# Bias rows repeated by DMA and summed on GpSimd in a four-layer graph network, with the loads and all queues in another order

### What does this kernel compute?

```python
h = relu(layernorm(x))            # layer 0: diffusion over 3 hops
e = leaky_relu(sj[:, None, :] + si[:, :, None] + ab)   # from (h @ Wv + bv) @ aw
T = adj * exp(e);  T = T / (sum(T, -1) + 1e-12)
H = sum over k of (Xk @ Wk[k] + bk[k]),  X0 = h, Xk+1 = T @ Xk
x = x + relu(H)
h = relu(layernorm(x))            # layer 1: graph attention
x = x + elu(softmax(where(adj > 0.5, leaky_relu(e'), -9e15)) @ (h @ W))
h = relu(layernorm(x))            # layer 2: three graph convolutions
y = relu(adj @ (h @ W1) + b1);  y = relu(adj @ (y @ W2) + b2)
x = x + adj @ (y @ W3) + b3
h = relu(layernorm(x))            # layer 3: 8 heads of attention
attn = softmax(mask(q @ k.T * scale)) * .33 + .33 * mask(adj) + .33 * exp(-mask(adj))
x = x + (attn @ v) @ Wout + bout
```

### What was edited?

The bias rows are loaded repeated to all 128 partitions (640 KB instead of 5 KB), straight into the tiles where they are used, and GpSimd adds the three hop biases with two additions. The matmuls with ones and VectorE's copies go. The first pair of graphs is the first load; the bias rows follow the third, the masks come after the weight g2. The matmuls on zeros are 13, 3 and 2 instead of 4, 8 and 4. The order of all loads and of the queues of all engines, and the PSUM bank of nearly every tile, are set anew.

```diff
-    WARM_UP = 4
+    WARM_UP = 13
-        b_rows = x4[0:KHOPS, :, :]
-        bk_rows, b3_row, bout_row = sb("bk_rows", [KHOPS, D]), b_rows[0:1, 0, :], b_rows[0:1, 1, :]
+        bk_rows = sb("bk_rows", [P, KHOPS, D])
...
-                sp.dma_start(bk_rows[:, :], l0_bk).then_inc(sem["b_in"], 16)
-                sp.dma_start(b3_row, l2_b3.rearrange("(a n) -> a n", a=1)).then_inc(sem["b_in"], 16)
-                sp.dma_start(bout_row, l3_bout.rearrange("(a n) -> a n", a=1)).then_inc(sem["b_in"], 16)
+                sp.dma_start(bk_rows[:, :, :], l0_bk.rearrange("(a k) n -> a k n", a=1).broadcast_to([P, KHOPS, D])).then_inc(sem["b_in"], 16)
+                sp.dma_start(b3_bc, l2_b3.rearrange("(a n) -> a n", a=1).broadcast_to([P, D])).then_inc(sem["b_in"], 16)
+                sp.dma_start(bout_bc, l3_bout.rearrange("(a n) -> a n", a=1).broadcast_to([P, D])).then_inc(sem["b_in"], 16)
...
-            load_bias_rows()
+            load_x(1)
             load_columns()
-            load_weight("k1")
-            load_x(1)
             load_wv_t()
             load_weight("k2")
+            load_x(2)
+            load_weight("k1")
             load_w1_t()
+            load_weight("k0")
+            load_weight("g1")
+            load_adj(1)
             load_weight("w1")
-            load_weight("k0")
-            load_x(2)
-            load_adj(1)
+            load_x(3)
+            load_bias_rows()
             load_adj_t(1)
-            load_weight("g1")
-            load_x(3)
             load_adj(2)
+            load_weight("wk")
+            load_weight("wq")
+            load_x(4)
+            load_weight("wout")
+            load_weight("wv")
+            load_adj(3)
+            load_x(5)
+            load_adj(4)
             load_weight("g2")
...
+            load_masks()
+            load_adj_t(2)
...
+            def biases():
+                gp.wait_ge(sem["b_in"], 48)
+                gp.tensor_tensor(bsum, bk_rows[:, 0, :], bk_rows[:, 1, :], ALU.add).then_inc(sem["bias_rows"], 1)
+                gp.wait_ge(sem["bias_rows"], 1)
+                gp.tensor_tensor(bsum, bsum, bk_rows[:, 2, :], ALU.add).then_inc(sem["bias_rows"], 2)
...
             power(0, 3)
+            biases()
             power(1, 1)
...
-            def biases():
-                dve.wait_ge(sem["bias_rows"], 1)
-                dve.tensor_copy(bias_rows[:, 0:2, :], bank_of("bias", 1, 0)).then_inc(sem["bias_rows"], 1)
-                dve.tensor_copy(bias_rows[:, 2, :], bank_of("bias", 1, 1)[:, 0:D]).then_inc(sem["bias_rows"], 1)
...
-            biases()
             f_stats0(1)
+            f_apply0(1)
+            attention_bias()
+            low_part("k2", D)
+            attention0_lo()
+            f_h0_lo(1)
+            f_stats0(2)
             low_part("k1", D)
...
-            def biases(**after):
-                free(after)
-                pe.wait_ge(sem["const_set"], 2)
-                pe.wait_ge(sem["b_in"], 48)
-                mm(bank_of("bias", 1, 0)[:, 0:D], ones[:, :], bk_rows[:, :])
-                mm(bank_of("bias", 1, 0)[:, D:2 * D], ones[0:1, :], b3_row)
-                mm(bank_of("bias", 1, 1)[:, 0:D], ones[0:1, :], bout_row).then_inc(sem["bias_rows"], 1)
...
             keep_clock(WARM_UP)
             pe.wait_ge(sem["const_set"], 3)
-            biases()
-            keep_clock(8)
+            attention_constant()
             attention0()
             f_transpose0(1)
-            attention_constant(bias_rows=1)
+            keep_clock(3)
+            f_hop2_hi(1, att0=1, c0=1)
+            f_hop2_lo(1)
             attention1()
-            f_hop2_hi(1, att0=1)
-            f_hop2_lo(1)
+            f_logits0(1)
             f_hop1(1)
-            f_logits0(1, att1_cols=1)
-            f_hop0(1, sup2=1)
-            keep_clock(4)
-            f_trans_T(1, h0_lo=1)
-            f_transpose0(2, bias_rows=1)
+            f_transpose0(2)
+            f_hop0(1, h0_lo=1)
+            f_trans_T(1, sup2=1)
+            keep_clock(2)
             f_agg1(1)
-            f_hop2_hi(2, sup2=1)
+            f_hop2_hi(2, trans=1)
```

More of the change, by code:

```diff
@@ L428, in _ @@
             power(0, 6)
+            masks(1)
             power(1, 4)
+            power(2, 2)
             x2_bias(2)
-            power(2, 2)
-            masks(1)
+            power(3, 1)
             bias(1)
-            power(3, 1)
-            distance(2)
[L436 to L441, removed]
+            masks(2)
+            x2_bias(3)
+            power(2, 3)
+            power(1, 5)
+            power(2, 4)
+            power(0, 7)
+            x3_bias(1)
+            probs(2, 1)
+            distance(2)
             bias(2)
-            power(1, 5)
+            power(1, 6)
+            probs(0, 1)
+            power(3, 2)
             power(0, 8)
-            probs(2, 1)
+            distance(3)
             masks(3)
-            distance(3)
-            probs(0, 1)
+            bias(3)
+            x3_bias(2)
             x2_bias(4)
[L450 to L453, removed]
             power(3, 3)
+            power(2, 5)
             probs(0, 2)
             probs(2, 2)
-            power(2, 5)
-            x2_bias(5)
-            masks(4)
             distance(4)
             power(1, 7)
+            masks(4)
+            x2_bias(5)
             power(2, 6)
+            x3_bias(3)
             probs(2, 3)
-            x3_bias(3)
-            bias(4)
+            power(3, 4)
             probs(0, 3)
             masks(5)
-            power(3, 4)
+            x2_bias(6)
+            bias(4)
+            x3_bias(4)
+            power(3, 5)
             distance(5)
[L470 to L473, removed]
             probs(0, 4)
             probs(2, 4)
+            bias(5)
             power(1, 8)
+            power(2, 7)
+            masks(6)
             distance(6)
-            masks(6)
-            power(2, 7)
             x2_bias(7)
+            x3_bias(5)
             bias(6)
-            x3_bias(5)
+            probs(0, 5)
             probs(2, 5)
-            probs(0, 5)
             power(3, 6)
+            power(2, 8)
+            distance(7)
             x2_bias(8)
[L487 to L490, removed]
             probs(0, 6)
@@ L493, in _ @@
             x3_bias(6)
+            power(3, 7)
+            masks(7)
+            x3_bias(7)
+            bias(7)
+            distance(8)
             masks(8)
-            distance(8)
-            power(3, 7)
-            x3_bias(7)
             power(3, 8)
@@ L734, in _ @@
             f_zt(1)
-            f_h1(3)
+            high_part("g2", D)
             f_agg1(4)
-            f_logits1(2)
-            f_h0(5)
             relu_hi(1, 1)
             relu(1, 1)
+            f_h0(5)
+            f_logits1(2)
+            f_h1(3)
             f_sup2(5)
+            s_sup_a(1)
+            high_part("g3", D)
+            f_exp1(2)
+            relu_hi(2, 1)
             f_row_logit(5)
-            s_sup_a(1)
+            relu(2, 1)
             f_exp0(5)
-            f_exp1(2)
+            f_neg(2)
+            f_wh(3)
             f_h1(4)
-            relu_hi(2, 1)
-            relu(2, 1)
-            f_neg(2)
+            f_logits1(3)
             f_elu(2)
-            f_wh(3)
-            f_logits1(3)
             s_sup_b(1)
+            f_trans_T(5)
             f_exp1(3)
-            f_trans_T(5)
             f_h0(6)
@@ L758, in _ @@
             f_neg(3)
+            f_wh(4)
+            f_elu(3)
+            f_sup2(6)
             f_apply2(2)
-            f_wh(4)
-            f_sup2(6)
-            f_elu(3)
             f_logits1(4)
             s_h3(1)
+            f_zt(2)
+            f_row_logit(6)
+            f_exp0(6)
             f_exp_adj(2)
-            f_row_logit(6)
-            f_zt(2)
-            f_exp0(6)
             f_exp1(4)
@@ L772, in _ @@
             relu(1, 2)
+            f_trans_T(6)
+            f_apply2(3)
+            f_agg1(6)
+            s_v(1)
             f_neg(4)
-            f_apply2(3)
+            f_zt(3)
             f_elu(4)
[L776 to L779, removed]
+            f_h1(5)
+            relu_hi(1, 3)
             s_sup_a(2)
             f_apply2(4)
-            relu_hi(1, 3)
+            s_k_01(1)
+            relu(1, 3)
             f_zt(4)
-            relu(1, 3)
             relu_hi(2, 2)
             relu(2, 2)
[L787 to L790, removed]
+            s_exps(0, 1)
             s_exps(2, 1)
             s_sup_b(2)
-            s_exps(0, 1)
             f_h0(7)
+            s_sup_a(3)
+            s_exps(3, 1)
+            relu_hi(1, 4)
+            s_exps(1, 1)
+            relu(1, 4)
             relu_hi(2, 3)
-            relu_hi(1, 4)
-            relu(1, 4)
-            s_exps(3, 1)
             f_wh(5)
             relu(2, 3)
-            s_exps(1, 1)
             s_sup_a(4)
+            f_exp_adj(3)
             f_sup2(7)
+            f_logits1(5)
             s_h3(2)
+            f_h1(6)
             f_row_logit(7)
-            f_h1(6)
```

(413 more changed lines are left out.)

572 lines of the change are left out of this document (220 added, 352 removed), and 50 rows, old and new, of the table BANK.

### What did one profiled run look like?

The page is one execution under the profiler, slowest core; times in us unless marked ns, Lnnn a source line. Parts: engine busy times, 40 slices in busy tenths (PEclk is TensorE's granted clock), DMA queues, the critical chain, the costliest instruction groups (busy, mean ns, idle before and its releaser), DMA issues.

```text
span 305.0 us, 7287 instructions; the slowest of 8 cores (301.3 to 305.0 us)
## 1 busy us (share of the span) xinstructions
PE 296.2 (97%) x2426; PEld 274.2 (90%) x2426; DVE 237.9 (78%) x889; ACT 193.5 (63%) x630; POOL 88.2 (29%) x114
## 2 busy tenths in 40 slices
PE   8898989999999999999999999999999999999995
PEld 3696979898999999999999999999999999999895
DVE  1549999999997797799889745787897878547984
ACT  2235777477885697568368676584685796428671
POOL 1101112214363181023603420244350535122021
PEclk9999999999999999999999999999999999999999
DMA  4970652101120000010001000100010001010002
GB/s 91 273 239 3 184 91 55 52 3 40 31 53 3 2 18 2 0 56 0 19 0 38 1 2 0 46 9 2 3 35 2 2 0 35 2 38 0 2 0 73
DMA packets 14895, 11.49 MB, mean 38 GB/s; under 512 B 2949, under 2 KB 13962, under 8 KB 14858
## 3 DMA queue, kind: packets, MB, share of 16 engines
q1 hardware_dynamic: 14858, 11.03, 13.2%
HBM read 8.93 MB, written 2.10 MB: 36 GB/s over the span
## 4 chain that ended last, share of the span: by engine, by line
PE 87%; DMA 5%; DVE 4%; ACT 1%; issue 1%; SPq 1%; POOL 0%; DVEq 0%; ACTq 0%
PE ps L1560 78%; PE ps L1863 5%; PE ps L1574 3%; DMA area_a<-l_wqkv 2%; DMA x<-x 2%; DVE stats L958 1%; DVE hn L971 1%; PE ps L1731 1%; PE ps L1670 0%; PE ps L1692 0%; ACT ps L550 0%; DVE h_lo L982 0%; POOL rstd L365 0%; ACT wv_hi L509 0%; DVE edge L1030 0%
## 5 line engine op out<-in xcount | busy, mean ns | idle before, releaser
L679 ACT ACTIVATE area_a<-ps,row_max 128x128 f32<-128x128 f32 x128 | 45.6, 393 | 14.7 <-DVE row_max L1158 14.6
L365 POOL TENSOR_TENSOR rstd<-veps,expo 128x2 f32<-128x2 f32 x32 | 24.4, 765 | 81.6 <-DVE veps L966 81.4
L1158 DVE CUSTOM_DVE_ANT_0 ps<-penalty,ps 128x128 f32<-128x128 f32 x128 | 32.7, 324 | 3.9 <-PE ps L1560 3.8
L679 ACT ACTIVATION_READ_ACCUMULATOR area_a<-ps,row_max 128x1 f32 x128 | 29.7, 232 | 0.0
L407 POOL TENSOR_TENSOR area_a<-area_a,inv_exps 128x512 f32<-128x512 f32 x16 | 17.4, 1090 | 40.2 <-DVE inv_exps L1164 39.9
L1560 PE MATMUL ps<-k_lo,h_hi 128*128 128x256 f32 (+1 forms) x96 | 27.9, 300 | 0.0
L1560 PE MATMUL ps<-k_hi,h_hi 128*128 128x256 f32 (+1 forms) x96 | 27.2, 292 | 0.0
L403 POOL TENSOR_TENSOR x_biased<-x,bias_rows 128x512 f32<-128x512 f32 x8 | 10.5, 1318 | 55.8 <-DVE x L1189 55.5
L958 DVE BATCH_NORM_STATS2 stats<-x 128x6 f32<-128x256 f32 x64 | 23.9, 414 | 2.8 <-DMA x<-x 2.6
L1560 PE MATMUL ps<-k_hi,h_lo 128*128 128x256 f32 (+1 forms) x96 | 25.2, 307 | 0.0
L1175 DVE TENSOR_TENSOR area_b<-ps,bias_T 128x512 f32<-128x512 f32 x32 | 21.2, 685 | 3.7 <-PE ps L1863 3.6
(11 more groups left out here) (168 smaller groups left out, 945.6 us busy)
## 6 DMA issues: line engine op xcount, KB each, us to landing
x<-x SPq DMA_DIRECT2D x8, 256.0 KB, 5.3
out_x<-x SPq DMA_DIRECT2D x8, 256.0 KB, 2.2
area_a<-l_wqkv SPq DMA_DIRECT2D x3, 512.0 KB, 8.8
adj_ij<-adj SPq DMA_DIRECT2D x8, 128.0 KB, 4.3
adj_ji<-adj_t SPq DMA_DIRECT2D x8, 128.0 KB, 3.0
area_b<-l_wk SPq DMA_DIRECT2D x3, 256.0 KB, 7.5
area_c<-l_w SPq DMA_DIRECT2D x2, 256.0 KB, 7.1
area_c<-l_wout SPq DMA_DIRECT2D x1, 512.0 KB, 7.2
```

What stands on the lines that cost most here:

```text
L365: gp.tensor_tensor(rstd[k][n % 2][:, :], veps[k][n % 2][:, :], expo[:, :], ALU.pow).then_inc(sem[f"rstd{k}"], 1)
L679: e = act.activation(half(exps, q)[:, i, :], bank(f"dots{q}", n)[:, i * N:(i + 1) * N], ACT.Exp, bias=half(row_max, q)[:, i:i + 1], scale= ...
L1158: last = dve.tensor_tensor_reduce(out=scores, in0=penalty[n % 2][:, q // 2, :], in1=scores, scale=1.0, scalar=CAP, op0=ALU.add, op1=ALU.mi ...
```

### What were the times without the change?

| | before |
|---|---|
| median of 3 runs | 305.43 us (304.62 to 305.47) |
| the profiled execution: its own time | 306.96 us |
| its span (slowest core, core 1) | 305.0 us; the cores 301.3 to 305.0 |
| TensorE busy | 296.2 us (97%) |
| VectorE busy | 237.9 us (78%) |
| ScalarE busy | 193.5 us (63%) |
| GpSimd busy | 88.2 us (29%) |
| granted clock, mean of core 1 | 0.998 |
| chain that ended last | TensorE 87%, DMA 5%, VectorE 4% |

### What was predicted before the run?

TensorE was taken as the bound, never free from 100 to 200 us, so only an earlier start or fewer holes in the first 60 us could gain: 305.4 - 4.3 + 0.6 = 301.7 us, between 299.4 and 304.6.

### Faster or slower?

Run time went down by 0.53%.

The changed kernel takes 304.17 us (median of 11 runs) against 305.47 us: a ratio of 0.9947, 95% interval 0.9925 to 0.9968. It is faster by 1.6 us by that ratio, where 3.7 us was forecast; the ratio leaves out one execution of the changed kernel that fell into a slower state (314.41 us), and the bare medians are 1.3 us apart. The time lies inside the stated range, near its slow end; the gain is less than half of the forecast.

The account below looks back on a forecast made before the run.

Parts of the forecast that it names:

- x issued first starts the dense part about 4.3 us earlier, near 11.5 us: Kernel start: x lands near 5.0 us instead of 9.65, so dense matmuls start some 4.3 us before the former 15.8.
- The removed bias matmuls and copies bring nothing: Kernel start: three bias matmuls (3.1 us) and two VectorE copies (1.1 us) lay in waiting for x; removal adds nothing.
- The clock rises with the same delay, so it adds no term: Early dense part: 1.2 GHz lasted some 4.7 us into it before; same delay expected after the earlier start, no extra term.
- Given back: 0.6 us, for 2.1 us of transfer and a VectorE that might not follow: Loss: 640 KB of repeated bias rows before adj_t and wk, 2.1 us at 311 GB/s, and nearly full VectorE: 0.6 us.
- The slower side: Before 60 us: late weights and full VectorE grow holes from 3.1 to 8.5 us or more; 306.5 us, chance 0.08.

### Why the forecast of 3.7 us was more than the 1.6 us measured

**The main cause of what was measured.** The new order and the longer row of matmuls on zeros together are worth 5.0 us: with the bias rows shrunk to 5 KB into one partition the kernel took 300.33 us, a ratio to the kernel before of 0.9836. The repeated loading gives 3.4 us of that back: the difference from there to the measured 0.9947, times 305.5 us. It is slow because every partition reads the same row of HBM: with the same 640 KB read from different rows for each of the 128 partitions the ratio was 0.9858, so that some 2.7 of the 3.4 us go with the address; the other 0.7 us are less than the intervals can tell. In the changed kernel the DMA engines moved 35 to 83 GB/s from 14 to 20 us at a busy share of 0.55 to 1.03, and with different rows 250 to 293 GB/s at the same place. The two repeated loads of 128 KB land 3.6 and 3.2 us after the one before them (issue 7.76, 8.77 and 9.38 us, and 9.0, 11.6 and 14.2 us to landing), which is 36 to 41 GB/s.

**x issued first starts the dense part about 4.3 us earlier, near 11.5 us.** Right in kind, too large in size. The dense part is the stretch of matmuls on the k weights. The first statistics of x stand at 3.66 us instead of 9.67 on the slowest core, and the dense matmuls begin at 9.55 there instead of 15.91. Over the eight cores they begin at 9.7 us in the mean, against 14.3 before: 4.6 us earlier. But 1.3 us of this is the clock: with 4 matmuls on zeros instead of 13, and the bias rows of 5 KB, the mean is 11.0 us, 3.3 us earlier than before, and the kernel gained 3.2 us (ratio 0.9896). So the early x with the new queues is worth 3.2 us, and not 4.3.

**The removed bias matmuls and copies bring nothing.** On the slowest core before, both were over at 7.1 us, and x came at 9.65. On another core of the kernel before (core 6) the statistics of x follow VectorE's second copy at once, at 7.11 us, so there the copies were in the way. What their removal brings was not tried alone.

**The clock rises with the same delay, so it adds no term.** Wrong. With 13 matmuls on zeros straight up to the attention columns, the dense matmuls are 0.12 us apart from the first one on in six of eight cores. With 4 of them, and the rows shrunk, they were 0.21 us apart at first on all eight, and the kernel was 1.8 us slower (uncertain by more than 1 us). The forecast had the trace's 0.21 us pace in hand, but did not ask what the change from 4 to 13 did to it.

**Given back: 0.6 us, for 2.1 us of transfer and a VectorE that might not follow.** This is the step that failed the forecast: the term should have been 3.4 us. The transfer was priced at the 311 GB/s of ordinary loads, and the repeated ones of 128 KB ran near 40 GB/s; and the wait was priced as if it were over when the data is there. On the slowest core TensorE waited 5.8 us, and when it resumed, its granted clock was 0.50 for some 6 us. Moving the load of `adj_t` in front of the rows did not help (ratio 0.9959), as the next instruction of VectorE's queue needs the sum of the hop-bias rows. That sum came late for a second reason: GpSimd's wait counts all three repeated loads. On the slowest core of that run it began its additions at 23.91 us, though the only rows that they read had landed at 16.3 and `adj_t` at 16.8. How much of the 3.4 us a count of their own, with `adj_t` in front, would save is open.

The sum in the measured sizes: 3.2 us for the earlier start and the new queues, 1.8 us for the clock, less 3.4 us, makes 1.6 us. These are differences along one chain of runs, so they must add up; they show sizes and prove nothing more. The forecast was 4.3 less 0.6. That the time still lay in the stated range is luck in part: a gain of 1.8 us that was left out offset part of a loss that was priced 2.8 us too low.

**The slower side** was to come from late weights and a full VectorE, by holes in TensorE's work before 60 us that grow from 3.1 us to 8.5 or more. The holes did grow on the slowest core, to 7.3 us from the start of the dense part on, but for another reason: 5.8 us of them are the one wait above. No late weight was the last wait of the slowest core; the late transfers were the bias rows and what was queued behind them.

**The clock after the wait.** The Trainium skill ("TensorE: Matmul & The Clock Gate", in the section on why this matters for kernels) warns that an idle gap between bursts of matmuls returns the engine to its lower clock. This trace agrees: 1.00 before the wait of 5.8 us, 0.50 after it, with matmuls 0.21 us apart. It also shows falls without such a gap: on core 7 the clock went to 0.50 at 10.0 us, where the last idle stretch of TensorE had been 0.6 us. What set off that one is open.

**The price of HBM reads.** The Trainium skill ("DMA: Bandwidth & Descriptors", in the section on latency and other measured facts) has a related pattern, in which tiles whose rows lie a large power-of-two distance apart in HBM are copied at down to about half the full rate, with crowding of one memory channel as an inference. The runs here show the case of distance zero, near 40 GB/s, and can't show its mechanism; whether the cores disturb each other in it wasn't tried.

### What carries over to other kernels?

Don't price a load that repeats one row to all partitions by its bytes: look in the trace for a stretch in which the DMA share is high and the GB/s are low, and swap in other addresses of the same size to prove it. Let an early instruction wait only for the load that it reads, and not for a count that later rows share. Small rows that an early instruction of a strictly ordered queue needs may be better brought in once and spread on the chip while an engine is idle, as the kernel before did; that, in the new order, was not tried. A wait of TensorE early in the kernel has two prices, its own length and the slower matmuls behind it; and since the slowest of eight cores sets the time, the worst delay of a transfer counts and not its mean.

### What did the runs show of the hardware that was not expected?

- 128 KB read as one 1 KB row 128 times took 3.2 to 3.6 us, 36 to 41 GB/s, on the slowest core, and it varies: from issue to landing the last of the three loads took 14.2 us on core 2 and 9.6 us on core 5 of the same execution.
- The gap of TensorE of 5.8 us was followed by about 6 us of matmuls at 0.50 of the clock. About half of the 4.8 us by which that core trailed another came after the wait.
- With the same queue of matmuls on zeros, most cores had the high level in the first dense matmuls and some did not: two of eight in the changed kernel, two with the rows in one partition. In the run with other rows one core ran at 0.50 from 7.8 to 18 us, without a wait over 1.2 us, and was the slowest of its run.
- The column of the granted clock can show 1.00 at the start of a program where the pace of the matmuls is that of the low level: with 4 matmuls on zeros it did so on all eight cores, with dense matmuls 0.21 us apart.
